# One exp over two banks in the attention heads, with the value products moved ahead of the second pair of score products

**Profiler page.** The page is one execution under the profiler, slowest core; times in us unless marked ns, Lnnn a source line. Parts: engine busy times, 40 slices in busy tenths (PEclk is TensorE's granted clock), DMA queues, the critical chain, the costliest instruction groups (busy, mean ns, idle before and its releaser), DMA issues.

```text
span 1426.8 us, 20821 instructions
## 1 busy us (share of the span) xinstructions
PE 1390.5 (97%) x6679; PEld 634.0 (44%) x6679; DVE 978.8 (69%) x1465; ACT 1080.8 (76%) x1177; POOL 379.7 (27%) x487
## 2 busy tenths in 40 slices
PE   7899898999999999999999999999999999999997
PEld 5323253344444444444444444444444444444445
DVE  7887484466667676667666666766676677667667
ACT  2688566877877877787787778777877877787782
POOL 6211153221222122122212212221222122122217
PEclk7999998999999999999999999999999999999999
DMA  4820043101110110111011101101110111111236
GB/s 128 191 60 1 0 163 133 45 16 44 45 44 29 44 44 23 35 44 44 29 44 44 32 27 44 44 29 44 44 38 21 44 44 34 40 44 48 115 119 236
DMA packets 30163, 82.03 MB, mean 57 GB/s; under 512 B 5538, under 2 KB 9955, under 8 KB 29552
## 3 DMA queue, kind: packets, MB, share of 16 engines
q1 hardware_dynamic: 29616, 81.45, 17.7%
q0 software_dynamic: 512, 0.13, 0.1%
HBM read 61.37 MB, written 19.92 MB: 57 GB/s over the span
## 4 chain that ended last, share of the span: by engine, by line
PE 93%; DVE 3%; ACT 2%; issue 1%; POOL 1%; DMA 0%; DVEq 0%; ACTq 0%; POOLq 0%
PE banks L1406 27%; PE banks L1407 27%; PE banks L1393 27%; PE banks L1235 2%; PE banks L1275 2%; PE banks L1336 2%; PE banks L1222 2%; PE banks L1349 1%; ACT banks L714 1%; PE banks L1259 1%; PE banks L1374 1%; PE banks L1334 1%; PE banks L1179 1%; DVE hres L1062 1%; DVE nmax L990 0%
## 5 line engine op out<-in xcount | busy, mean ns | idle before, releaser
L1062 DVE SCALAR_TENSOR_TENSOR hres<-banks,cur,hres 128x512 f32<-128x512 f32 x864 | 630.1, 749 | 315.7 <-PE banks L1393 315.0
L1406 PE MATMUL banks<-xT,wreg 128*128 128x512 f16 x1792 | 681.2, 380 | 3.6 <-ACT banks L714 1.8
L1407 PE MATMUL banks<-xT,wreg 128*128 128x512 f16 x1792 | 680.9, 380 | 0.0
L711 ACT ACTIVATE banks<-banks,cur 128x1024 f32<-128x1024 f32 x392 | 426.5, 1088 | 159.2 <-PE banks L1407 159.2
L1393 PE MATMUL banks<-zT,wreg 128*128 128x512 f16 x1792 | 532.8, 379 | 0.0
L714 ACT ACTIVATE banks<-banks,cur 128x1024 f32<-128x1024 f32 x392 | 426.6, 1088 | 80.8 <-PE banks L1407 79.8
L1406 PEld LDWEIGHTS banks<-xT,wreg 128*128 128x128 f16 x1792 | 175.3, 98 | 228.9 <-DVE sums L1078 10.1
L1407 PEld LDWEIGHTS banks<-xT,wreg 128*128 128x128 f16 x1792 | 175.7, 98 | 205.5 <-issue 1.8
L1393 PEld LDWEIGHTS banks<-zT,wreg 128*128 128x128 f16 x1792 | 175.3, 98 | 206.3
L548 POOL CAST zT<-sums 128x512 f16<-128x512 f32 x112 | 68.6, 612 | 721.4 <-DVE sums L1078 721.4
L550 POOL TENSOR_TENSOR zT<-sums,zT 128x512 f16<-128x512 f32 x112 | 129.7, 1158 | 9.0
(11 more groups left out here) (157 smaller groups left out, 613.6 us busy)
## 6 DMA issues: line engine op xcount, KB each, us to landing
qst<-gu_q SPq DMA_DIRECT2D x56, 512.0 KB, 3.3
qst<-dn_q SPq DMA_DIRECT2D x28, 512.0 KB, 4.4
hkeep<-hres SPq DMA_DIRECT2D x16, 512.0 KB, 2.7
xT<-hkeep SPq DMA_DIRECT2D x8, 512.0 KB, 7.3
out<-xT SPq DMA_DIRECT2D x16, 256.0 KB, 3.0
qkd<-hres SPq DMA_DIRECT2D x8, 384.0 KB, 3.2
wreg<-hkeep SPq DMA_DIRECT2D x5, 512.0 KB, 8.0
out<-wreg SPq DMA_DIRECT2D x10, 256.0 KB, 2.1
```

Of the source, the lines that this page charges most:

```text
L711: act.activation(bank(0, 2), bank(0, 2), ACT.Copy, scale=cur[:, a, k:k + 1])\
L1062: dve.scalar_tensor_tensor(out=av, in0=ps, scalar=sc, in1=av, op0=ALU.mult, op1=ALU.add)\
L1406: pe.matmul(bank(2 * m + h), w, xT[:, 2 * p + h, k, 0, :], start=(k == 0), stop=False, skip_group_check=k > 0)
L1407: pe.matmul(bank(2 * m + h), w, xT[:, 2 * p + h, k, 1, :], start=False, stop=True, skip_group_check=k > 0)\
```

**Old kernel.**

| | before |
| --- | --- |
| time, median of 3 | 1430.14 us |
| the profiled execution's own time | 1428.58 us |
| its span | 1426.8 us |
| PE, ACT, DVE, POOL busy over the span | 1390.5, 1080.8, 978.8, 379.7 us |
| window 120 to 135 us (heads): PE, ACT, DVE, POOL busy | 14.97, 13.18, 11.85, 1.54 us |
| granted clock in that window | 1.00 |
| first and last transposed score product (L1235) | 48.2 and 163.8 us |
| ACT exp of 128 x 512 (L678), mean of one | 595 to 597 ns |
| ACT copy of the maxima rows (L681), mean of one | 590 ns |
| PE product of 128 x 512 in bf16 (L1235), mean of one | 384 ns |
| pieces of the chain of waits from 119.41 us: row maxima, sT(2), scores(1), sT(3), value products, sT(0), scores(0), sT(1) | 0.31, 0.32, 0.43, 0.22, 0.99, 0.32, 0.43, 0.22 us |
| DVE starts on scores(0) at 122.55 us; its products are from 121.85 us, 0.60 us long | |
| the chain's piece of the output transposes (L1319), one slot in four | 0.59 us |

**Reference program.**

```python
h = einsum('bsr,dr->bsd', A.T[x], B) * 2                # 4 x 512 tokens, 1024 channels
q, k, v = heads(layernorm(h) @ Wqkv.T + b)              # 8 heads x 16
attn = softmax(einsum('bhqd,bhkd->bhqk', q, k)) / sqrt(128)
h = h + merge(attn @ v) @ Wo.T + bo
z = silu(layernorm(h) @ Wg.T) * (layernorm(h) @ Wu.T)   # int4 weights, scale per 128 inputs
h = h + z @ Wd.T
```

**Modification.** One exp instruction now reads both banks (4 and 5) and writes 1024 columns, so there are two in a slot instead of four, and `ex_made` counts pairs. TensorE makes the two products of a pair one after the other and waits, before the first, for the exp of the pair before. The value products move ahead of the second pair, and the second half of the scores moves behind it.

```diff
@@ ScalarE, head_slot @@
-                for k in range(TB):
+                for j in range(2):
                     if live(u, 2):
-                        act.wait_ge(scoreT_ps, (u - 2) * TB + k + 1)
-                        act.activation(exps(u - 2)[:, k, :], bank(4 + k % 2), ACT.Exp).then_inc(ex_made, 1)
-                    if k == 1 and live(u, 1):
+                        act.wait_ge(scoreT_ps, (u - 2) * TB + 2 * j + 2)
+                        act.activation(exps(u - 2)[:, 2 * j:2 * j + 2, :], bank(4, 2), ACT.Exp).then_inc(ex_made, 1)
+                    if j == 0 and live(u, 1):
                         act.wait_ge(maxrow_ps, u)
@@ TensorE, scores_t @@
-                        if u >= 3 or k >= 2:
-                            pe.wait_ge(ex_made, (u - 2) * TB + k - 1)
+                        if k % 2 == 0 and (u >= 3 or k >= 2):
+                            pe.wait_ge(ex_made, (u - 2) * 2 + k // 2)
@@ TensorE, head_slot @@
                 scores_t(0)
+                scores_t(1)
                 scores(0)
-                scores_t(1)
                 if live(u, 1):
...
                     x.then_inc(maxrow_ps, 1)
-                scores_t(2)
-                scores(1)
-                scores_t(3)
                 if live(u, PV_LAG):
 
                     g, k = (u - PV_LAG) // HG, (u - PV_LAG) % HG
-                    pe.wait_ge(ex_made, TB * (HG * (g + 1) - 1) + k + 1)
+                    pe.wait_ge(ex_made, 2 * (HG * (g + 1) - 1) + k // 2 + 1)
...
                     if k == TB - 1:
                         x.then_inc(pv_ps, 1)
+                scores_t(2)
+                scores_t(3)
+                scores(1)
```

More of the change, by code:

```diff
@@ L1353, in _ @@
             pe.wait_ge(wo_in, 16)
-            pe.wait_ge(ex_made, NU * TB)
+            pe.wait_ge(ex_made, NU * 2)
             pe.wait_ge(Bs_in, 16 * TERMS)
```

**Predicted.** TensorE sets the pace until the reduction loop binds, taking a steady slot from 3.25 to about 4.45 us. 20 slots add 24 us, six transpose slots 5, early slots take 3 off, the last two add 1: 27 us, 1457 us, range 1447 to 1470.

**Effect.** Run time went up by 1.6%.

The changed kernel takes 1452.74 us, the median of four runs (1449.77 to 1453.55), against 1429.48 us for the kernel before in the same comparison. The ratio is 1.0162, with a 95% interval of 1.0148 to 1.0177, so the change makes the kernel 23 us slower. The profiled execution has a span of 1450.1 us against 1426.8.

A forecast was written before the change was run, and what follows sets the result against it.

The forecast's parts named there:

- the reduction loop: Heads stage, steady slot: value products, pair, second scores, reduction and GpSimd steps form a loop of 4.45 us, which binds.
- The second loop, just behind: Heads stage: both banks come free only with a slot's second exp, a loop of 4.2 to 4.3 us.
- The saving on ScalarE is worth nothing: Heads stage: two exps at 1.09 us save ScalarE about 0.2 us a slot, worth nothing as it isn't the limit.
- The steady slot: Heads stage: a steady slot grows from 3.25 to about 4.45 us; for 20 slots that is 24 us.
- row maxima and value products: Reduction loop, on TensorE: the two kinds of products added one after the other, 0.35 + 0.99 us.
- the pair: Reduction loop, on TensorE: the second transposed pair, ahead of the second scores, takes 0.54 us.
- from the second scores to the reduction: Reduction loop: from the start of the second scores to VectorE's reduction, 0.22 + 0.38 + 0.10 us.
- reduction, GpSimd and the way back: Reduction loop: 1.22 us of reduction, 0.53 for two GpSimd steps, 0.10 back to TensorE.
- Slots with an output transpose: Heads stage: six such slots already took some 3.85 us and gain about 0.9 each, 5 us.
- The early slots: Heads stage, early: VectorE was already the limit or other products fill the gap; 3 us taken off.
- the clock: TensorE in the new gaps: if the granted clock fell, the kernel would be slower than forecast; no size given.

**Why the prediction was right, and where its terms were off.**

The prediction said 1457 us with a range of 1447 to 1470, slower because TensorE, full before, would wait in a loop through VectorE's reduction of the scores. Measured were 1452.7 us, 23 us more than before, and that loop.

**Main cause.** In the new order TensorE makes the second half of the scores last in its slot, behind the value products and the second transposed pair. The row maxima of the next slot need the reduction of these scores, so value products, pair, scores, reduction and two GpSimd steps form a closed loop of 4.06 us (the reduction loop), where TensorE's own work was 3.25 us per slot. The loop is seen piece by piece in the chain of waits, and with the four single exps put back into the new order the slot stayed at 4.06 us and the kernel took 1449.3 us. So of the 23 us, the order alone explains 21; the rest is not clear of the noise. With the reduction taken over half of the columns as well, 0.69 us instead of 1.23, the slot of that kernel fell to 3.53 us, by as much as the reduction, so nothing else in the new order held it at 4.06.

**The second loop, just behind: right, and 0.3 us too long.** The prediction said that both banks, freed by one exp, make a loop of 4.2 to 4.3 us right behind the first. It exists, at 3.94 us: with the shared exp kept and only the reduction cut from 1.23 to 0.69 us, the slot fell from 4.06 to 3.94 and no further, and its chain went through the exp. So undoing either half of the change leaves all of the steady loss (slots of 4.06 us with the order alone, 4.45 with the shared exp alone), and their costs don't add: the shared exp alone in the old order cost 29.5 us, the new order alone 20.9, both together 23.

**"The saving on ScalarE is worth nothing": right.** In 30 us of the heads ScalarE was busy for 26.05 us before and TensorE for 29.94. A shared exp took 1.02 us against 1.19 for two, a smaller price than the 1.09 that the prediction took from a row of another kind of operation, and the time went up all the same.

**The steady slot: mis-sized.** Forecast 4.45 us, measured 4.06. The terms, forecast and measured from start to start in the timeline: row maxima and value products 1.34 and 1.17; the pair 0.54 and 0.44; from the second scores to the reduction 0.70 and 0.64; reduction, GpSimd and the way back 1.85 and 1.81. The forecast terms add up to 4.43, not 4.45. The largest error is the first: the two kinds were added as if TensorE made one after the other, while the trace shows them interleaved when they stand side by side. When the second scores stood between them, they took 0.31 and 0.99 us. The Trainium skill, TensorE: Matmul & The Clock Gate, "Part 3: Packing small matmuls — row/col tiling", says that products whose outputs lie in different groups of 32 partitions can run in the array together. Both kinds are of that narrow form (2 and 32 output partitions), and this trace agrees: 1.17 us side by side against 1.30 apart. That this is what saves the 0.13 us was not tested by itself.

**Slots with an output transpose: right in kind.** They hide part of the loss, since the transposes fill the gap. A group of four slots took 13.6 us before and 16.4 after, 2.8 more; the forecast was 3 x 1.2 + 0.9 = 4.5. Three plain slots make 2.4 of the 2.8, so the one with the transpose lost 0.4, where 0.9 was forecast.

**The early slots: the wrong sign.** The prediction took 3 us off for them, on the ground that VectorE was the limit there or other products would fill the gap. Slots are counted here by ScalarE's copies of the row maxima, one in each. The 17 slots from the first copy to the 18th lost 15.3 us, 0.90 a slot, against 0.70 in the last fourteen. For the first five the ground held: four of them grew by only 0.40 to 0.44 us, half of the 0.81 of a plain steady slot. Two things outweighed it.

- In two slots TensorE's clock fell in the profiled execution, to a granted clock of 0.61 and 0.54 from 52 to 56 us and of 0.50 and 0.68 from 114 to 118 us; the kernel before shows 1.00 in both slots. They grew by 2.1 and 2.0 us where their neighbours grew by 0.4 to 1.1. In the first, six projection products took 2.65 us instead of 1.46; in the second, value products, pair and scores took 3.35 us of the chain instead of 1.85. An estimate from these rows is 3 us for both, which is nearly all that the early slots lost beyond 0.70 each. The prediction named the clock only as a risk.
- In three slots, which grew by 1.0 to 1.1 us, the first GpSimd step took 0.51 us instead of 0.19. It took as long in the kernel before, but there it was hidden, and now it stands on the loop.

The slot in which VectorE makes a reciprocal of 2.94 us ahead of both reductions grew by only 0.4 us, from 5.10 to 5.48.

That the change brings the falls of the clock is not shown, as there is one profiled execution of each kernel. The new order with four single exps has such a stretch too (0.50 from 54 to 58 us, 0.68 from 58 to 60), and full clock from 114 to 118. With the shared exp kept and the reduction over half of the columns, the clock is full in both stretches and the early slots took 9 of the 15 us less, but a shorter reduction also helps where VectorE is the limit, so the two can't be told apart there.

The two errors, some 6 us too much for the last fourteen slots and some 2 too little for the rest, partly cancelled, and that is part of why the total came within 5 us.

**What to carry to other kernels.**

When a pipelined slot is bound by one full engine, write down each closed loop that runs from a product through another engine back to the next slot's product, and add up what stands inside it; a reorder that moves long work into such a loop costs as soon as the loop exceeds the full engine's own time. An instruction that handles two buffers at once saved 0.17 us here (1.02 against 1.19 for two exps) but frees both buffers only at its end, so the producer must have other work for its whole length. Here it did not: in the old order the shared exp alone took the slot from 3.25 to 4.45 us. Undoing one half of a change and finding the time unmoved doesn't acquit that half: shorten the other loop first.

**What the runs showed of the hardware.**

**GpSimd's small cast takes 0.19 or 0.51 us.** In the timeline of the changed kernel, four slots in which VectorE is at that moment in an operation of 128 x 448 elements with two inputs from SBUF have 0.51 us, and one beside 128 x 392 elements has 0.45 (start us, length us):

```profile
98.24 0.62 DVE L955 TENSOR_TENSOR sums<-sums 128x448 f32<-128x448 f32 x1
98.39 0.51 POOL L517 CAST nparts<-nmax 128x4 bf16<-128x4 f32 x1 [3.99 <-DVE nmax L990]
```

The kernel before has the same cast of 0.51 us beside the same kind of operation, and its plain slots there were 3.29 to 3.36 us, nearly the usual. On the loop through reduction and GpSimd that binds the changed kernel, the 0.32 us show in full: slots of 4.38 and 4.39 instead of 4.06. With the reduction taken over half of the columns, where this loop had slack, such casts took 0.51 us again and three of their four slots stayed at 3.94. The Trainium skill, GPSIMD Engine Reference, "Key points", says that GpSimd shares its SBUF interfaces with VectorE and contends with operations that have two SBUF inputs; the trace agrees for these casts.

**The clock after a gap.** One slot has a reciprocal of 2.94 us on VectorE ahead of both reductions. In the changed kernel TensorE then waited 1.7 us for the inputs of the row maxima (111.7 to 113.4 us), after gaps of 0.8 us (to 106.6) and 0.3 us (to 110.7), and its granted clock fell to the lower of its two levels, 1.2 GHz (windows of the changed kernel: start and end, length, busy time and instructions of PE, PEld, DVE, ACT and POOL, granted clock, DMA share, GB/s):

```profile
112.00:114.00 2.00, 0.59 (x11) 0.36 (x12) 1.97 (x5) 0.55 (x2) 0.65 (x2) 0.97 0.00 0
114.00:116.00 2.00, 2.00 (x10) 0.28 (x3) 0.39 (x1) 0.42 (x1) 0.00 (x0) 0.50 0.00 0
```

Value products that took 0.86 us on the chain took 1.51, and that slot was 5.56 us long. In the new order with four single exps TensorE had the same gap of 1.7 us behind the reciprocal, but the clock stayed at 1.00 and the slot after it was 4.06 us. Why the clock fell in the one and not in the other wasn't settled by a run.
